# Epsilon and the sign of the output's mean on GpSimd instead of VectorE

### What does this kernel compute?

```python
# attention: o[t] = q[t] . state[t],  state[t] = state[t-1]*gate[t] + v[t] k[t]^T
o = (o - o.mean(-1)) / sqrt(o.var(-1) + 1e-5) * gamma + beta         # "o"
r = x + (o * silu(x @ Wg)) @ Wout
x2 = (r - r.mean(-1)) / sqrt(r.var(-1) + 1e-5)                       # "r"
h = silu(x2 @ w1.T * s1) * (x2 @ w2.T * s2)
h = gelu(h @ h1.T * s3)
h = gelu(h @ h2.T * s4)
e = x2 + h @ w3.T * s5
out = (e - e.mean(-1)) / sqrt(e.var(-1) + 1e-5)                      # "e"
```

### Which lines change?

The additions of epsilon (o, r, e, and the four of the last batch row) are issued by GpSimd, in place in the tile that the power then overwrites, and each power waits for its addition. The negative mean of e is made by GpSimd between the power and the product, in place in e_shift. VectorE keeps statistics and aggregates. Three var tiles and e_minus fall away.

```diff
-            def rstd_of(b, var, var_ready, rstd, rstd_ready):
+            def rstd_of(b, mv, mv_ready, var_ready, rstd, rstd_ready):
+                pool.wait_ge(mv_ready, TILES * (b + 1))
+                nc.gpsimd.tensor_tensor(rstd[:], mv[:, :, 1], eps[:], ALU.add).then_inc(var_ready, 1)
                 pool.wait_ge(var_ready, b + 1)
-                nc.gpsimd.tensor_tensor(rstd[:], var[:], half_neg[:], ALU.pow).then_inc(rstd_ready, 1)
+                nc.gpsimd.tensor_tensor(rstd[:], rstd[:], half_neg[:], ALU.pow).then_inc(rstd_ready, 1)
...
             def e_rstd_of(b):
                 pool.wait_ge(out_ready, TILES * b + 1)
-                rstd_of(b, e_var, e_var_ready, e_rstd, e_rstd_ready)
+                rstd_of(b, e_mv, e_mv_ready, e_var_ready, e_rstd, e_rstd_ready)
+                nc.gpsimd.tensor_scalar(e_shift[:], e_mv[:, :, 0], -1.0, 1.0, ALU.mult,
+                                        ALU.mult).then_inc(e_minus_ready, 1)
                 pool.wait_ge(e_rstd_ready, b + 1)
                 pool.wait_ge(e_minus_ready, b + 1)
-                nc.gpsimd.tensor_tensor(e_shift[:], e_minus[:], e_rstd[:], ALU.mult).then_inc(e_shift_ready, 1)
+                nc.gpsimd.tensor_tensor(e_shift[:], e_shift[:], e_rstd[:], ALU.mult).then_inc(e_shift_ready, 1)
...
             for j in range(TILES):
                 col = slice(j, j + 1)
+                pool.wait_ge(e_mv_ready, TILES * (B - 1) + j + 1)
+                nc.gpsimd.tensor_tensor(e_rstd[:, col], e_mv[:, col, 1], eps[:, col], ALU.add).then_inc(e_var_ready, 1)
                 pool.wait_ge(e_var_ready, B + j)
-                nc.gpsimd.tensor_tensor(e_rstd[:, col], e_var[:, col], half_neg[:, col],
+                nc.gpsimd.tensor_tensor(e_rstd[:, col], e_rstd[:, col], half_neg[:, col],
                                         ALU.pow).then_inc(e_rstd_ready, 1)
                 if j < TILES - 1:
+                    pool.wait_ge(out_ready, TILES * (B - 1) + 1)
+                    nc.gpsimd.tensor_scalar(e_shift[:, col], e_mv[:, col, 0], -1.0, 1.0, ALU.mult,
+                                            ALU.mult).then_inc(e_minus_ready, 1)
                     pool.wait_ge(e_rstd_ready, B + j)
                     pool.wait_ge(e_minus_ready, B + j)
-                    pool.wait_ge(out_ready, TILES * (B - 1) + 1)
-                    nc.gpsimd.tensor_tensor(e_shift[:, col], e_minus[:, col], e_rstd[:, col],
+                    nc.gpsimd.tensor_tensor(e_shift[:, col], e_shift[:, col], e_rstd[:, col],
                                             ALU.mult).then_inc(e_shift_ready, 1)
...
                 for j in range(TILES):
                     nc.vector.bn_aggr(mv[:, j], stats[:, j]).then_inc(mv_ready, 1)
-                dve.wait_ge(mv_ready, TILES * (b + 1))
-                nc.vector.tensor_tensor(var[:], mv[:, :, 1], eps[:], ALU.add).then_inc(var_ready, 1)
...
-                nc.vector.tensor_scalar(e_minus[:], e_mv[:, :, 0], -1.0, 1.0, ALU.mult,
-                                        ALU.mult).then_inc(e_minus_ready, 1)
...
                 nc.vector.bn_aggr(e_mv[:, j], e_stats[:, j]).then_inc(e_mv_ready, 1)
-                dve.wait_ge(e_mv_ready, seen)
-                nc.vector.tensor_tensor(e_var[:, col], e_mv[:, col, 1], eps[:, col], ALU.add).then_inc(e_var_ready, 1)
-                if j < TILES - 1:
-                    nc.vector.tensor_scalar(e_minus[:, col], e_mv[:, col, 0], -1.0, 1.0, ALU.mult,
-                                            ALU.mult).then_inc(e_minus_ready, 1)
```

More of the change, by code:

```diff
@@ L91, in gla_ffn_kernel @@
         o_mv = sb("o_mv", [P, TILES, 2])
-        o_var = sb("o_var", [P, TILES])
         o_rstd = sb("o_rstd", [P, TILES])
@@ L96, in gla_ffn_kernel @@
         r_mv = sb("r_mv", [P, TILES, 2])
-        r_var = sb("r_var", [P, TILES])
         r_rstd = sb("r_rstd", [P, TILES])
@@ L101, in gla_ffn_kernel @@
         full = sb("full", [P, SLOTS, L])
-        e_minus = sb("e_minus", [P, TILES])
         e_shift = sb("e_shift", [P, TILES])
@@ L106, in gla_ffn_kernel @@
         e_mv = sb("e_mv", [P, TILES, 2])
-        e_var = sb("e_var", [P, TILES])
         e_rstd = sb("e_rstd", [P, TILES])
@@ L341, in sum_over_k @@
                     nc.gpsimd.tensor_tensor(o_acc[:], first, y[:, k % 4], ALU.add).then_inc(summed, 1)
-            def rstd_of(b, var, var_ready, rstd, rstd_ready):
+            def rstd_of(b, mv, mv_ready, var_ready, rstd, rstd_ready):
+                pool.wait_ge(mv_ready, TILES * (b + 1))
+                nc.gpsimd.tensor_tensor(rstd[:], mv[:, :, 1], eps[:], ALU.add).then_inc(var_ready, 1)
                 pool.wait_ge(var_ready, b + 1)
-                nc.gpsimd.tensor_tensor(rstd[:], var[:], half_neg[:], ALU.pow).then_inc(rstd_ready, 1)
+                nc.gpsimd.tensor_tensor(rstd[:], rstd[:], half_neg[:], ALU.pow).then_inc(rstd_ready, 1)
             def o_rstd_of(b):
-                rstd_of(b, o_var, o_var_ready, o_rstd, o_rstd_ready)
+                rstd_of(b, o_mv, o_mv_ready, o_var_ready, o_rstd, o_rstd_ready)
             def r_rstd_of(b):
-                rstd_of(b, r_var, r_var_ready, r_rstd, r_rstd_ready)
+                rstd_of(b, r_mv, r_mv_ready, r_var_ready, r_rstd, r_rstd_ready)
             def e_rstd_of(b):
                 pool.wait_ge(out_ready, TILES * b + 1)
-                rstd_of(b, e_var, e_var_ready, e_rstd, e_rstd_ready)
+                rstd_of(b, e_mv, e_mv_ready, e_var_ready, e_rstd, e_rstd_ready)
+                nc.gpsimd.tensor_scalar(e_shift[:], e_mv[:, :, 0], -1.0, 1.0, ALU.mult,
+                                        ALU.mult).then_inc(e_minus_ready, 1)
                 pool.wait_ge(e_rstd_ready, b + 1)
                 pool.wait_ge(e_minus_ready, b + 1)
-                nc.gpsimd.tensor_tensor(e_shift[:], e_minus[:], e_rstd[:], ALU.mult).then_inc(e_shift_ready, 1)
+                nc.gpsimd.tensor_tensor(e_shift[:], e_shift[:], e_rstd[:], ALU.mult).then_inc(e_shift_ready, 1)
             def rest(b, layer, o):
@@ L1098, in token_stats, with mean_and_variance @@
                     nc.vector.bn_stats(stats[:, j], bank[:, tile(j)]).then_inc(stats_ready, 1)
-            def mean_and_variance(b, stats, stats_ready, mv, mv_ready, var, var_ready):
+            def mean_and_variance(b, stats, stats_ready, mv, mv_ready):
                 dve.wait_ge(stats_ready, TILES * (b + 1))
@@ L1117, in o_mean_and_variance @@
             def o_mean_and_variance(b):
-                mean_and_variance(b, o_stats, o_stats_ready, o_mv, o_mv_ready, o_var, o_var_ready)
+                mean_and_variance(b, o_stats, o_stats_ready, o_mv, o_mv_ready)
             def add_beta_part(b):
@@ L1144, in add_x @@
                 token_stats(b, A[0], r_stats, r_stats_ready)
-                mean_and_variance(b, r_stats, r_stats_ready, r_mv, r_mv_ready, r_var, r_var_ready)
+                mean_and_variance(b, r_stats, r_stats_ready, r_mv, r_mv_ready)
             def x2_normalise(b):
@@ L1187, in e_mean_and_variance @@
             def e_mean_and_variance(b):
-                mean_and_variance(b, e_stats, e_stats_ready, e_mv, e_mv_ready, e_var, e_var_ready)
-                nc.vector.tensor_scalar(e_minus[:], e_mv[:, :, 0], -1.0, 1.0, ALU.mult,
-                                        ALU.mult).then_inc(e_minus_ready, 1)
+                mean_and_variance(b, e_stats, e_stats_ready, e_mv, e_mv_ready)
             def flag_lo():
@@ L1337, in _ @@
             for j in range(TILES):
-                col = slice(j, j + 1)
                 seen = TILES * last + j + 1
```

### What does the profiler show before the change?

How to read it: one execution, slowest core, us unless ns; L and a number is a source line. 1 busy time by engine, 2 the same in 40 slices (tenths; PEclk the granted TensorE clock), 3 DMA queues, 4 the chain that set the end, 5 groups by cost and what they waited for, 6 DMA issues and landing times.

```text
span 178.4 us, 2680 instructions
## 1 busy us (share of the span) xinstructions
PE 162.1 (91%) x802; PEld 123.3 (69%) x802; DVE 142.0 (80%) x304; ACT 111.1 (62%) x179; POOL 114.9 (64%) x98
## 2 busy tenths in 40 slices
PE   0897989999889999999999999999999999999980
PEld 0765757768658786877778768578776875887870
DVE  0499989968798996698999987989998895864062
ACT  4554779993237736287683427667946288996731
POOL 8997898959807689972377998708685330705032
PEclk9999999999999999999999999999999999999999
DMA  3999920000000000000000000000010000031202
GB/s 105 297 387 416 396 70 0 0 4 0 4 0 0 0 2 0 4 2 0 0 0 0 0 0 0 0 0 0 4 59 0 0 2 0 4 85 48 61 4 63
DMA packets 6495, 8.97 MB, mean 50 GB/s; under 512 B 561, under 2 KB 5202, under 8 KB 5970
## 3 DMA queue, kind: packets, MB, share of 16 engines
q1 hardware_dynamic: 5906, 5.93, 10.5%
q0 software_dynamic: 576, 2.88, 4.2%
HBM read 7.76 MB, written 1.05 MB: 49 GB/s over the span
## 4 chain that ended last, share of the span: by engine, by line
PE 47%; DVE 12%; ACT 5%; issue 4%; POOL 2%; DVEq 0%; POOLq 0%
PE ffn L608 9%; PE ffn L617 8%; PE att L530 6%; PE att L514 3%; PE att L515 3%; PE ffn L586 3%; DVE f_lo L1173 3%; PE ffn L591 2%; PE att L655 2%; PE ffn L674 2%; PE att L643 2%; PE ffn L667 2%; ACT f_hi L894 2%; PE att L541 2%; DVE full L1162 1%
## 5 line engine op out<-in xcount | busy, mean ns | idle before, releaser
L1074 DVE TENSOR_TENSOR_SCAN state<-gate,att 128x512 f32<-128x512 f32 x32 | 38.3, 1208 | 1.9 <-PE att L530 1.9
L367 POOL TENSOR_TENSOR f_lo<-full,f_hi 128x512 fp32r<-128x512 f32 x18 | 23.0, 1291 | 25.1 <-DVE full L1162 18.1
L894 ACT ACTIVATE f_hi<-ffn,vec_cols 128x512 fp32r<-128x512 f32 x24 | 16.5, 687 | 27.4 <-PE ffn L617 27.0
L326 POOL TENSOR_TENSOR u_tok<-kv_tok 128x1024 f32<-128x1024 f32 x14 | 30.8, 2208 | 0.6 <-DVE o_acc L1094 0.5
L608 PE MATMUL ffn<-f_hi,h_hi 128*128 128x512 f32 x96 | 28.1, 408 | 0.2
L617 PE MATMUL ffn<-f_lo,h_hi 128*128 128x512 f32 x96 | 26.1, 399 | 0.0
L341 POOL TENSOR_TENSOR o_acc<-o_acc,y 128x512 f32<-128x512 f32 x16 | 20.6, 1290 | 7.7 <-DVE y L1086 7.5
L608 PEld LDWEIGHTS ffn<-f_hi,h_hi 128*128 128x128 f32 x96 | 17.6, 189 | 6.0 <-ACT f_hi L894 1.5
L617 PEld LDWEIGHTS ffn<-f_lo,h_hi 128*128 128x128 f32 x96 | 17.9, 189 | 4.1
L530 PE MATMUL att<-ident,u_tok 128*128 128x128 f32 x128 | 18.5, 275 | 1.3 <-DVE u_tok L1051 0.9
L530 PEld LDWEIGHTS att<-ident,u_tok 128*128 128x128 f32 x128 | 15.0, 141 | 5.5 <-DVE u_tok L1051 1.3
(11 more groups left out here) (177 smaller groups left out, 347.0 us busy)
## 6 DMA issues: line engine op xcount, KB each, us to landing
h_raw<-in_hT SPq DMA_DIRECT2D x2, 1024.0 KB, 12.2
h_hi<-in_hT POOLq DMA_DIRECT2D x2, 1024.0 KB, 12.0
x_tok<-in_x SPq DMA_DIRECT2D x4, 256.0 KB, 5.4
out<-out_tok SPq DMA_DIRECT2D x3, 256.0 KB, 2.3
w_raw<-in_w12T SPq DMA_DIRECT2D x1, 512.0 KB, 5.0
w_hi<-in_w12T POOLq DMA_DIRECT2D x1, 512.0 KB, 8.7
xT_raw<-in_xT SPq DMA_DIRECT2D x1, 256.0 KB, 2.7
proj_raw<-in_proj SPq DMA_DIRECT2D x2, 128.0 KB, 2.4
```

The costliest lines, as they stand in the source:

```text
L326: nc.gpsimd.tensor_tensor(u_tok[:, j].rearrange("p k (h v) -> p k h v", v=DH), v_b.unsqueeze(1).to_broadcast([P, DH, HEADS, DH]), k_b.unsq ...
L367: nc.gpsimd.tensor_tensor(lo[:, o], full_block(layer, o), hi[:, o].bitcast(F32), ALU.subtract).then_inc(pool_rested, 1)
L894: nc.scalar.activation(hidden[layer][0][:, o], bank[:], ACT.Gelu, scale=scales[:, 1 + layer, o:o + 1]).then_inc(gelu_hi_ready, 1)
L1074: nc.vector.tensor_tensor_scan(state[:, k % 3], gate[:, b], A[2 + k % 2][:], 0.0, ALU.mult, ALU.add).then_inc(scanned, 1)
```

### How fast was the old version?

| what | before |
|---|---|
| median of 3 runs | 180.81 us (180.43 to 182.13) |
| profiled execution, its own time | 180.24 us |
| span of the profile | 178.4 us |
| TensorE matmul busy | 162.1 us (91%) |
| VectorE busy | 142.0 us (80%), 304 instructions |
| GpSimd busy | 114.9 us (64%), 98 instructions |
| ScalarE busy | 111.1 us (62%) |
| chain that ended last | PE 47%, DVE 12%, ACT 5%, issue 4%, POOL 2% |

### What happened to the run time?

The edit cost 0.65% of the run time.

The changed kernel takes 183.03 us in the median (22 runs), the kernel before 181.92 us beside it (22 runs). The ratio is 1.0065, with a 95% interval of 1.0037 to 1.0094: slower by 0.7 to 1.7 us, most likely by 1.2 us.

The account below looks back on a forecast made before the run. Where the change acts, short chains hopping between VectorE and GpSimd were taken as the bound, TensorE in between. Delays of 0.3 + 0.65 + 0.7 = 1.65 us led to a forecast of 182.4 us, range 181.3 to 183.3 us.

Parts of the forecast that it names:

- each power start about 0.08 us later: Four batch rows: addition on GpSimd takes 0.20 us plus 0.08 us until the power; about 0.3 us in all, some hidden.
- the outer product start 0.5 us later: Batch row 2: delays of 0.08, 0.26 and 0.17 us before the outer product; r's addition stands behind it; normalisation moves 0.65 us.
- 0.5 and 0.28 less 0.10 us: Batch row 2: outer product's delay, then r's addition behind it, less the 0.10 us between product and power of r before.
- the sign, put down at 0.17 us: Batch row 2: e's sign on GpSimd delays the outer product by 0.17 us, part of its 0.5 us.
- a tile take GpSimd 1.2 us and set the pace: Last four tiles: 0.20 + 0.08 + 0.54 + 0.17 + 0.08 + 0.17 us each on GpSimd; fourth power starts 0.7 us later.
- The sum of 0.3, 0.65 and 0.7 us: Whole kernel: delays of the four batch rows, batch row 2 and the last tiles add up to 1.65 us.
- the strongest way to the other side: Freed VectorE slots (21 x 0.16 us) move scans and sums up, the powers' delays vanish in slack: about 180.0 us.

### Why was the prediction right, and which of its terms were not?

The forecast was 182.4 us, slower by under 1%, and 183.03 us was measured beside 181.92 us, slower by 1.2 us or 0.65%. The main cause of the outcome is what was forecast: the normalisations wait for powers in GpSimd's queue, and that queue had to carry the moved operations in front of them, while VectorE's freed 3.0 us brought nothing. Two numbers show it. With the e part of batch rows 0 to 2 put back on VectorE, the stretch from o's aggregate to the x2 normalisation of batch row 2 fell from 6.95 to 6.44 us. With only the additions for o and r moved, the kernel lost 0.7 us in the trace (1.0038 by the runs). Together with 0.1 to 0.2 us for the last row these make the 1.3 us by which the traces differ.

That 183.03 us lies near the forecast 182.4 us is in part luck. The forecast started from 180.81 us, the median of three runs, and added 1.65 us; the 22 runs beside the changed kernel have their median at 181.92 us, 1.1 us higher, and the change cost 0.45 us less than forecast. The two errors have opposite signs.

- The forecast had each power start about 0.08 us later, since the addition before it takes a little longer on GpSimd, 0.3 us in all over four batch rows. From o's aggregate in batch row 1 to the power it was 0.65 us before and 0.73 us after: 0.08 us. But little was hidden. From o's aggregate to the x2 normalisation batch rows 1 and 3 took 0.14 and 0.19 us longer, and row 0 handed on about 0.07 us. These 0.3 us measured 0.4 us, without batch row 2. In the traces an addition of 128x4 took 0.20 us on GpSimd and 0.16 us on VectorE. This agrees in its direction with the Trainium skill, GPSIMD Engine Reference, section 3.1, which names two software hops in the dispatch of an instruction there against one on VectorE.
- In batch row 2 it had the outer product start 0.5 us later and r's addition stand behind it: 0.65 us for the normalisation. The mechanism held, the size was low: 0.80 us. Of this 0.51 us were the e part, by its being put back, and 0.28 us o and r, by their being moved alone. Its own figures, 0.5 and 0.28 less 0.10 us, add up to 0.68 us. The rest is mostly in front of the outer product, which started 0.63 us later: the term that was mis-sized is the sign, put down at 0.17 us. From the start of e's power to the start of the product of sign and power it was 1.09 us before (108.40 to 109.49 us) and 1.34 us after (108.99 to 110.33 us), so that the sign cost 0.25 us. The product now stands behind two waits for operations of its own queue and starts 0.14 us after the sign's end.
- In the last row it had a tile take GpSimd 1.2 us and set the pace: 0.7 us. The mechanism held and the size was low again: 1.29 us per tile, and 0.94 us more from the first aggregate to the last normalisation. Its terms add up to 1.24 us, so that rounding alone lost 0.1 us over three tiles, and from the start of the sign to the start of the product it was 0.34 us, not 0.17 and 0.08 us. With the whole last row put back on VectorE all of the 0.94 us went (4.04 us as before), with the signs alone put back 0.63 us.
- The sum of 0.3, 0.65 and 0.7 us, 1.65 us in all, was added to the time. This is the step that failed. Up to the last normalisation the change cost 2.1 us, more than forecast, and the sum took for granted that every microsecond there reaches the end. 0.8 us did not: from the last normalisation to the end of the span it took 3.1 us before and 2.3 us after. A pure delay of 0.78 us, made with two useless powers in the kernel before, left the end of the span where it was, and a further 1.01 us moved it by 1.0 us. So the last row, by the forecast the largest term with 0.7 us, was worth 0.1 to 0.2 us. That the sum came out near the time is luck as well: terms that were too small and one that was too large made up for each other in part.
- As the strongest way to the other side it named the freed VectorE slots, which could move scans and sums up and hide it all. They did not. Between the x2 normalisation of one row and the aggregate of the next it took 27.44 to 27.47 us in all kernels, with or without VectorE's additions.

Why the end is 0.8 us longer in the kernel before is not isolated. It is not the store of tile 2 in the same queue: with that store issued by ScalarE, the issue of the last store took 0.35 in place of 1.04 us, but the end came 3.0 us after the last normalisation as before. One thing separates all ten traces, though. Near the end each has a transfer of 16 KB in an instruction queue, one packet of 0.9 to 1.3 us. The kernel before between 175.00 and 176.40 us, then the changed kernel between 176.40 and 177.40 us (packets, MB, share of the time of the 16 DMA engines; 5.5% of 16 times 1.00 us are 0.88 us):

```profile
q8 instruction: 1, 0.02, 5.6%
```

```profile
q8 instruction: 1, 0.02, 5.5%
```

By the traces' DMA records this transfer runs in the kernel before from 175.07 to 176.33 us, and the last store is issued within it, at 175.68 us; in the changed kernel it runs from 176.48 to 177.36 us, and the last store follows it at 177.84 us. In the five traces with the issue inside the transfer the last store lands 2.2 to 2.5 us after its issue and the end comes 3.0 to 3.2 us after the last normalisation; in the five with the issue behind it these are 1.6 us and 2.3 to 2.6 us. The two useless powers left the transfer where it was (175.08 to 176.10 us) and moved the store past it (176.47 us); putting the last row back on VectorE brought the store into it again (177.96 to 178.91 us, issue at 178.11 us), which is why that gained next to nothing, if the transfer is the cause. No run moved the transfer by itself, so it is the likely cause and not a shown one.

In the Trainium skill, DMA: Bandwidth & Descriptors, section "Anatomy of one DMA", the fixed part of a transfer (one issued by GpSimd, there) is about 2.0 us, nearly constant, and mostly the wait for the confirmation of the last write. For these stores, issued by SyncE, the time to landing was not constant: the same 64 KB store landed 1.6 us after its issue in the changed kernel and 2.2 us in the kernel before with the moved store. By that page alone the 0.8 us would not have come back; the measurement decides.

### What carries over to other kernels?

Before moving a small operation to an engine that is less busy on average, look at the engine's queue at the places where others wait for it: GpSimd was at 64% and yet without a gap in batch row 2, where one addition and one sign cost 0.5 us. Count each operation that is put in front of a waited-for one with its own wait, 0.28 us for a 0.20 us addition with the power behind it, also when it belongs to a different result. And check what lies behind the last compute step: if a useless delay there doesn't move the end, as 0.8 us didn't here, a loss of up to that size at the very tail doesn't show in the time, and taking it back gains little: 0.94 us in the last row brought 0.1 us.

### What did the runs show of the hardware?

The time from the last normalisation to the end is not a constant of the kernel. It was 3.0 to 3.2 us in five kernels whose last row kept at least its signs on VectorE, 2.6 us and 2.3 us in those with that row on GpSimd, and 2.3 us with a pure delay. The issue of a 64 KB store took 0.35 us or up to 1.26 us. The longer ends are those of the five traces in which the last store was issued while a 16 KB instruction transfer was running, the shorter ones those of the five in which that transfer was over.

In the traces the two groups of runs, 1.3 us apart, go with TensorE's first 20 us. The timelines of the kernel before and, second, of the one with the last row back on VectorE, whose batch row 1 is 1.3 us later:

```profile
16.09 0.39 PE L515 MATMUL att<-q_lo,rep 128*128 128x512 f32 x1
...
16.32 0.40 PE L514 MATMUL att<-q_hi,rep 128*128 128x512 f32 x1
```

```profile
16.66 0.63 PE L517 MATMUL att<-q_lo,rep 128*128 128x512 f32 x1
...
17.09 0.63 PE L516 MATMUL att<-q_hi,rep 128*128 128x512 f32 x1
```

In both traces matmuls of 128x512 take 0.63 us until 12.5 us or so; in the first they are at 0.39 us from 16.1 us on, in the second only from about 19 us on. From start to start it is 0.43 us for those of 0.63 us and 0.23 us for those of 0.39 us, nearly the factor of two between the two levels of the clock, 1.2 and 2.4 GHz. The profile prints a granted clock of 1.00 for this time in both, but that is no reading: the records of the clock begin only at 13.7 us in the first trace and at 18.0 us in the second, and time without a record counts as full clock. In all ten traces it is so: in the three whose batch row 1 is 1.2 to 1.3 us later the records begin at 17.9 to 18.5 us, and matmuls of 128x512 still take 0.63 us at 17.1 us; in the seven others the records begin at 12.9 to 14.0 us and they take 0.39 us from 16.1 us on. So the groups are most likely runs in which the clock rose earlier or later. Before that TensorE was equally busy in both traces (2.00 us of the two from 10 to 12 us, 1.56 and 1.55 us of the two from 12 to 14 us), and what decides between them wasn't tried.
